# A two-layer kernel on one core: attention's first step computed at the end of the first layer, in shared tiles

**Profiler page.** One profiled execution on the slowest core, in us unless ns is written; L12 is line 12 of the kernel. 1 busy time (PEld: TensorE's weight loads), 2 busy tenths in 40 slices (PEclk: granted clock), 3 DMA queues, 4 the chain that ended last, 5 costly groups with the idle time before them and its releaser, 6 DMA issues.

```text
span 1250.7 us, 30127 instructions
## 1 busy us (share of the span) xinstructions
PE 1198.0 (96%) x6936; PEld 1031.7 (82%) x6936; DVE 982.6 (79%) x2212; ACT 746.3 (60%) x2002; POOL 954.3 (76%) x1120
## 2 busy tenths in 40 slices
PE   5987899999999999999999999999999999999887
PEld 3665788888888888888888888888888888888765
DVE  6544688888888888888888888888888888888757
ACT  4222666666666666666666666666666666666522
POOL 3666888878888888888888878888888888888425
PEclk9988999999999999999999999999999999999999
DMA  7785544444444444444444444444444444442003
GB/s 291 240 289 186 161 111 107 114 124 122 120 122 115 117 105 119 124 120 121 115 117 109 113 124 122 120 122 115 113 108 120 124 120 121 114 117 74 18 16 103
DMA packets 204073, 156.60 MB, mean 125 GB/s; under 512 B 157193, under 2 KB 157322, under 8 KB 203026
## 3 DMA queue, kind: packets, MB, share of 16 engines
q1 hardware_dynamic: 192098, 130.94, 38.2%
q0 software_dynamic: 8192, 16.79, 4.9%
q10 hardware_dynamic: 3760, 8.60, 1.8%
HBM read 145.73 MB, written 10.51 MB: 125 GB/s over the span
## 4 chain that ended last, share of the span: by engine, by line
PE 83%; POOL 3%; DVE 2%; issue 2%; ACT 1%; POOLq 0%; DVEq 0%; ACTq 0%
PE slot L916 17%; PE ring L885 11%; PE slot L161 7%; PE slot L159 6%; PE slot L160 6%; PE o_bank L159 6%; PE o_bank L160 6%; PE o_bank L161 6%; PE wo_bank L159 5%; PE wo_bank L161 5%; PE wo_bank L160 5%; PE ring L959 2%; POOL prob L1193 1%; POOL vraw L185 1%; PE slot L992 1%
## 5 line engine op out<-in xcount | busy, mean ns | idle before, releaser
L185 POOL DMA_INDIRECT vraw<-in_v_rows,rows x256 | 252.1, 985 | 115.7 <-issue 61.7
L1041 ACT CAST pt_hi<-ring 128x512 fp32r<-128x512 f32 x320 | 187.5, 587 | 196.4 <-PE ring L885 195.4
L1193 POOL TENSOR_SCALAR prob<-prob,rsum 128x640 f32<-128x640 f32 x256 | 228.3, 908 | 60.1 <-DVE rsum L1333 59.9
L1099 ACT ACTIVATE prob<-score,nbias,rms 128x640 f32<-128x640 f32 x256 | 236.4, 924 | 40.0 <-DVE nbias L1327 39.8
L1241 DVE TENSOR_TENSOR pt_lo<-ring,pt_hi 128x512 fp32r<-128x512 f32 x320 | 219.1, 685 | 48.5 <-ACT pt_hi L1041 48.4
L1323 DVE CUSTOM_DVE_ANT_0 score<-slot,mask 128x640 f32<-128x640 f32 x256 | 208.3, 814 | 4.1 <-ACT prob L1099 3.0
L885 PE MATMUL ring<-ident,prob 128*128 128x128 f32 x1280 | 191.9, 273 | 4.3 <-POOL prob L1193 4.2
L885 PEld LDWEIGHTS ring<-ident,prob 128*128 128x128 f32 x1280 | 157.1, 141 | 40.0 <-POOL prob L1193 5.1
L159 PE MATMUL slot<-w_hi,x1ts 128*128 (+1 forms) x512 | 178.0, 348 | 0.0
L161 PE MATMUL slot<-w_hi,x1ts 128*128 (+1 forms) x512 | 172.9, 338 | 0.0
L160 PE MATMUL slot<-w_lo,x1ts 128*128 (+1 forms) x512 | 172.4, 337 | 0.0
(11 more groups left out here) (189 smaller groups left out, 2639.6 us busy)
## 6 DMA issues: line engine op xcount, KB each, us to landing
x1ts<-x1t_scratch SPq DMA_DIRECT2D x64, 512.0 KB, 3.9
mask<-mask_scratch SPq DMA_DIRECT2D x64, 320.0 KB, 3.3
raw<-in_weights SPq DMA_DIRECT2D x63, 320.0 KB, 2.9
kraw<-in_k_pages SPq DMA_DIRECT2D x1024, 16.0 KB
rope<-rope_scratch SPq DMA_DIRECT2D x64, 256.0 KB, 3.0
wc<-in_adapter_w SPq DMA_DIRECT2D x8, 1024.0 KB, 6.2
x1t_scratch<-x1t ACTq DMA_DIRECT2D x8, 512.0 KB, 5.2
vraw<-in_v_rows,rows POOLq DMA_INDIRECT x256
```

What stands on the lines that cost most here:

```text
L185: nc.gpsimd.indirect_dma_start(vraw[:, c, :], None, t["v_rows"], bass.IndirectOffsetOnAxis(rows[:, c:c + 1], 0)).then_inc(s_v, 16)
L1041: nc.scalar.copy(pt_hi[u][:, :], ring[kt % 2][:, :]).then_inc(ev[f"pt_hi_out{kt}"], 1)
L1099: nc.scalar.activation(prob[i0][:, h, :], score[h % 2][:, :], ACT.Exp, bias=nbias[:, h:h + 1], scale=rms[i0][:, h:h + 1], accum_out=psum_r ...
L1193: last = nc.gpsimd.tensor_scalar(prob[i0][:, h, :], prob[i0][:, h, :], rsum[:, h:h + 1], 1.0, ALU.mult, ALU.mult)
```

**Old kernel.**

| | us |
|---|---|
| median of 3 timed runs | 1255.53 (1253.21 to 1256.09) |
| the profiled execution's own time | 1252.99 |
| its span in the profile | 1250.7 |
| PE busy | 1198.0 (96%) |
| PE weight loads busy | 1031.7 (82%) |
| DVE busy | 982.6 (79%) |
| POOL busy | 954.3 (76%) |
| ACT busy | 746.3 (60%) |

**Task.**

```python
# first layer
c = einsum('bij,bkj->bik', x, L0_cond_weight[adapter_ids])
y = einsum('bth,oh->bto', c, W_base) + b_base
z = einsum('bth,erh->bter', c, lora_A[active])
alpha = softmax(log(domain_prior[active] + EPS) + logits, axis=-1)   # logits of the router, from c
x1 = x + y + einsum('bteo,bte->bto', einsum('bter,eor->bteo', z, lora_B[active]) * 2.0, alpha)
# attention: 32 query heads, 8 key/value heads, D = 128, batch b
q = x1 @ Wq.T;  k = x1 @ Wk.T;  v = x1 @ Wv.T
q = rope(rmsnorm(q, q_norm_w), pos);  k = rope(rmsnorm(k, k_norm_w), pos)
k_all = concat([k_cache[block_table], k]);  v_all = concat([v_cache[block_table], v])
probs = softmax(where(valid, q @ k_all.T * SCALE, -1e30))
o = (probs @ v_all) @ Wo.T
# last: Hadamard rotation of o, fp8 rounding, product with weight_q, scales, bias
out = x1 + ffn(o)
```

**Change tried.** Attention's step FIRST moves, but for the gathers and the value split, from the second block to the end of the first: the rotary products, their sum, the mean squares and inverse roots, the scaled key, the query transposes and their split. The tiles it writes are now shared by both blocks and lie where the first layer's `w0`, `xt0`, `ct_hi0`, `ct_lo0` and second `yz` bank are. The transposes of batches 0 and 1 are written straight into `x1ts`, and their two reloads are gone. In step 8 the base product of batch 7 comes ahead of the LoRA term of batch 6, and the projections of batch 0 ahead of the transpose of batch 6; those of batch 1 follow step 9. On ScalarE's stream the stores of tables, `x1b` and `x1t` are issued after the copy of `zst` and not at the end of a step, and two more steps are unrolled. A memset of 128 x 1024 moves to the second block. The wait for the stores of even batches moves from the end of the first block to ScalarE's first exponential of step 1.

```diff
+def step_done(step):
+
+    return step + 2
+
+
+def rotate_queries(nc, src, table, qk_cos, qk_sin):
+
+
+    half = D // 2
+    by_head = lambda ap: ap.rearrange("p (h d) -> p h d", h=G)
+    wave = lambda at, n: table[:, at:at + n].unsqueeze(1).to_broadcast([128, G, n])
+    q_in, q_sin = by_head(src[:, 0:G * D]), by_head(qk_sin[:, 0:G * D])
+    nc.vector.tensor_tensor(by_head(qk_cos[:, 0:G * D]), q_in, wave(0, D), ALU.mult)
+    for lo, hi in ((0, half), (half, 0)):
+        last = nc.vector.tensor_tensor(q_sin[:, :, lo:lo + half], q_in[:, :, hi:hi + half], wave(D + lo, half), ALU.mult)
+    return last
...
+def rotate_key(nc, src, table, qk_cos, qk_sin):
+
+
+    half = D // 2
+    kc = src[:, G * D:(G + 1) * D]
+    nc.vector.tensor_tensor(qk_cos[:, G * D:(G + 1) * D], kc, table[:, 2 * D:3 * D], ALU.mult)
+    for lo, hi in ((0, half), (half, 0)):
+        last = nc.vector.tensor_tensor(qk_sin[:, G * D + lo:G * D + lo + half], kc[:, hi:hi + half],
+                                       table[:, 3 * D + lo:3 * D + lo + half], ALU.mult)
+    return last
...
+        xt = [shared.xt_even, sb("xt1", [128, CH * S])]
...
+        w0 = shared.front[:, :].rearrange("p (c n) -> p c n", c=CH)
...
+        ct_hi, ct_lo = ([even, sb(f"{n}1", [128, CH * S], F32R)] for n, even in (("ct_hi", shared.ct_hi), ("ct_lo", shared.ct_lo)))
...
+        yz = [shared.slot[1], shared.ring_pair]
...
+        def x1t_of(st, d):
+
+            return shared.x1t[st.value + d] if st.fixed and st.value + d < 2 else x1t[st.parity(d)]
...
-                if st.fixed and st.value == B - 2:
-                    for u in two:
-                        sp.wait_ge(s_st[u], 32)
-                        sp.dma_start(shared.x1t[u][:, :].bitcast(F32), flat(x1t_dram[u:u + 1])).then_inc(shared.s_x1t[u], 16)
...
-            sp.wait_ge(s_st[0], 16 * B)
...
+            for s in shared.s_x1t:
+                pe.sem_inc(s, 16)
...
+                def base_product():
+                    if st.fixed and st.value == 1:
+                        pe.wait_ge(s_w0_lo, CH)
+                    pe.wait_ge(ev["ct_lo_out"], st.past(-1))
+                    pe.wait_ge(ev["zs_out"], st.past(-3))
+                    pe.wait_ge(ev["base_out"], st.past(-3))
+
+                    for at, lo, done in ((512, L0HALF, "z_put"), (0, 0, "y_put")):
+                        split3(nc, yz[q][:, at:at + L0HALF],
+                               [((ct_hi[q][:, c * 128:(c + 1) * 128], ct_lo[q][:, c * 128:(c + 1) * 128]),
+                                 (w0_hi[:, c * L0COLS + lo:c * L0COLS + lo + L0HALF],
+                                  w0_lo[:, c * L0COLS + lo:c * L0COLS + lo + L0HALF])) for c in range(CH)],
+                               True, True).then_inc(ev[done], 1)
+
+                last_base = st.fixed and st.value == B
+                if last_base:
+                    base_product()
...
+                if st.has(-1, B) and not last_base:
+                    base_product()
+                if last_base:
+
+                    pe.wait_ge(ev["x1t_lo"], step_done(0))
+                    pe.wait_ge(ev["w_lo_a"], st.past(-1))
+                    pe.wait_ge(ev["base_out"], st.past(-2))
+                    pe.wait_ge(ev["zs_out"], st.past(-2))
+                    first_projections(nc, shared, 0).then_inc(ev["proj"], 1)
                 if st.has(-2, B):
                     pe.wait_ge(ev["x1_out"], st.past(-2))
                     for c in range(CH):
                         last = nc.tensor.transpose(xt_bank[:, c * 128:(c + 1) * 128],
                                                    x1[p][:, c * 128:(c + 1) * 128], ident[:, :])
                     last.then_inc(ev["x1t_put"], 1)
-                if st.fixed and st.value >= B:
-
-                    u = st.value - B
-                    pe.wait_ge(shared.s_x1t[u], 16)
-                    pe.wait_ge(ev["w_lo_a"], st.past(-1 - u))
-                    if u == 0:
-                        pe.wait_ge(ev["base_out"], st.past(-2))
-                        pe.wait_ge(ev["zs_out"], st.past(-2))
-                    else:
-                        pe.wait_ge(ev["c_out"], st.past(-2))
-                        pe.wait_ge(ev["ct_lo_out"], st.past(-2))
-                    first_projections(nc, shared, u).then_inc(ev["proj"], 1)
 
             run_steps(pe, 0, 4, B, END, body)
+
+            pe.wait_ge(ev["x1t_lo"], step_done(1))
+            pe.wait_ge(ev["c_out"], step_done(B - 1))
+            pe.wait_ge(ev["ct_lo_out"], step_done(B - 1))
+            first_projections(nc, shared, 1).then_inc(ev["proj"], 1)
+            pe.wait_ge(ev["qk_sum"], step_done(0))
+            pe.wait_ge(ev["base_out"], step_done(B - 1))
+            pe.wait_ge(ev["zs_out"], step_done(B - 1))
+            for h in range(G):
+                last = nc.tensor.transpose(shared.ring[1][:, h * S:(h + 1) * S], shared.qk_rot[:, h * D:(h + 1) * D], ident[:, :])
+            last.then_inc(ev["q_put"], 1)
...
+                if st.has(-2, B):
+                    j = st.number(lambda v: v - 2)
+                    act.wait_ge(ev["rope_out"], st.past(-2))
+                    act.wait_ge(ev["tab_out"], st.past(-2))
+                    st.hold()
+                    act.dma_start(flat(rope_dram[bass.ds(j, 1)]), rope[p][:, :]).then_inc(s_tab[p], 16)
+                    act.dma_start(flat(mask_dram[bass.ds(j, 1)]), mask[p][0:1, :]).then_inc(s_tab[p], 16)
+                if st.has(-3, B):
+                    j = st.number(lambda v: v - 3)
+                    act.wait_ge(ev["x1b_out"], st.past(-3))
+                    act.wait_ge(ev["x1t_hi"], st.past(-3))
+                    act.wait_ge(ev["x1t_lo"], st.past(-3))
+                    st.hold()
+                    act.dma_start(flat(x1b_dram[bass.ds(j, 1)]), x1b[q][:, :]).then_inc(s_st[q], 16)
+                    act.dma_start(flat(x1t_dram[bass.ds(j, 1)]), x1t_of(st, -3)[:, :].bitcast(F32)).then_inc(s_st[q], 16)
                 if st.has(0, B):
                     act.wait_ge(ev["c_done"], st.past())
                     act.wait_ge(ev["ct_put"], st.past(-2))
@@ -468,26 +528,28 @@
                 if st.has(-2, B):
                     act.wait_ge(ev["x1t_put"], st.past(-2))
 
-                    if not st.fixed or st.value >= 4:
+                    if not st.fixed or st.value >= 6:
                         act.wait_ge(s_st[st.parity(-4)], st.loads(-4, 2))
-                    nc.scalar.copy(x1t[p][:, 0:CH * S], xt_bank[:, :]).then_inc(ev["x1t_hi"], 1)
-                if st.has(-2, B):
-                    j = st.number(lambda v: v - 2)
-                    act.wait_ge(ev["rope_out"], st.past(-2))
-                    act.wait_ge(ev["tab_out"], st.past(-2))
-                    st.hold()
-                    act.dma_start(flat(rope_dram[bass.ds(j, 1)]), rope[p][:, :]).then_inc(s_tab[p], 16)
-                    act.dma_start(flat(mask_dram[bass.ds(j, 1)]), mask[p][0:1, :]).then_inc(s_tab[p], 16)
-                if st.has(-3, B):
-                    j = st.number(lambda v: v - 3)
-                    act.wait_ge(ev["x1b_out"], st.past(-3))
-                    act.wait_ge(ev["x1t_hi"], st.past(-3))
-                    act.wait_ge(ev["x1t_lo"], st.past(-3))
-                    st.hold()
-                    act.dma_start(flat(x1b_dram[bass.ds(j, 1)]), x1b[q][:, :]).then_inc(s_st[q], 16)
-                    act.dma_start(flat(x1t_dram[bass.ds(j, 1)]), x1t[q][:, :].bitcast(F32)).then_inc(s_st[q], 16)
-
-            run_steps(act, 0, 4, B, END + 1, body, s_spare)
+                    nc.scalar.copy(x1t_of(st, -2)[:, 0:CH * S], xt_bank[:, :]).then_inc(ev["x1t_hi"], 1)
+
+            run_steps(act, 0, 6, B, END, body, s_spare)
+            first = shared.slot[1]
+            act.wait_ge(ev["proj"], step_done(0))
+            nc.scalar.copy(shared.vn[0], first[:, WP - D:WP]).then_inc(ev["vn_out"], 1)
+            nc.scalar.activation(shared.sq[:, G * D:(G + 1) * D], first[:, G * D:(G + 1) * D], ACT.Square,
+                                 accum_out=shared.ssum[:, G:G + 1]).then_inc(ev["sq_k"], 1)
+            act.wait_ge(ev["q_parts"], step_done(0))
+            for h in range(G):
+                last = nc.scalar.activation(shared.sq[:, h * D:(h + 1) * D], first[:, h * D:(h + 1) * D], ACT.Square,
+                                            accum_out=shared.ssum[:, h:h + 1])
+            last.then_inc(ev["sq_out"], 1)
+            body(Step(act, END, END, s_spare))
+            act.wait_ge(ev["qk_sum"], step_done(0))
+            act.wait_ge(ev["rms_out"], step_done(0))
+            nc.scalar.activation(shared.k_rot, shared.qk_rot[:, G * D:(G + 1) * D], ACT.Copy,
+                                 scale=shared.rms[0][:, G:G + 1]).then_inc(ev["k_rot_out"], 1)
+            act.wait_ge(ev["q_put"], step_done(0))
+            nc.scalar.copy(shared.qt_hi, shared.ring[1]).then_inc(ev["q_hi"], 1)
...
+            nc.gpsimd.memset(shared.half_neg[:, :], -0.5).then_inc(s_half, 1)
...
```

(106 more changed lines are left out.)

1 line of the change is left out of this document (removed).

**Estimate beforehand.** TensorE and GpSimd take turns around the change, with GpSimd pacing after the boundary and DMA load limiting the first layer. 1255.5 - 4.2 + 4.3 - 4.8 gave about 1250.8 us, range 1246.0 to 1255.0.

**Outcome.** The edit hardly moved the run time (+0.46%).

| | us |
|---|---|
| median after, 5 timed runs | 1260.06 (1257.81 to 1261.61) |
| median before, 5 timed runs beside them | 1253.66 (1252.88 to 1256.09) |
| ratio after / before | 1.0046, 95% interval 1.0030 to 1.0062 |
| the profiled execution's own time, after | 1261.61 |
| its span | 1259.4 |

A forecast was written before the change was run, and what follows sets the result against it.

The forecast's parts named there:

- first layer, to the end of the last base product: First layer: shorter waits for stores and two 512 KB reloads off busy DMA queues win 4 to 5 us.
- new order, to the last `x1`: End of first layer: last LoRA product waits for batch 6's split behind the first projections, costing about 2 us.
- tail ahead of the boundary: End of first block: it now ends with the queries' split, adding transposes, a copy and a subtraction, some 2.3 us.
- behind the boundary, to the second group of gathers: GpSimd's path behind the boundary: 5.5 us before the first gather become a 0.95 us memset and issue, saving about 4.2 us.
- the earlier stores free ScalarE and give back 4 to 5 us: First layer: ScalarE's 4.15 us x1t store wait should go, TensorE's 2.96 us of zst waits shrink; with reloads 4 to 5 us.
- a shift of GpSimd's lead moves the end by as much: TensorE waits 3.94 us for GpSimd's probabilities, so shifting that moment moves the end equally, up to 3.94 us or slightly more.
- The way to the slower side: First layer stays load-bound, gives nothing back; serial tail delays boundary 3 us more than counted: 1258.5 us; slower chance 0.08.

**Why the prediction was wrong.**

The prediction was 1250.8 us, faster; the kernel is slower, 1260.06 against 1253.66 us.

**The main cause** is two parts of the change together: the new order of step 8 of the first layer (the base product of batch 7 ahead of the LoRA term of batch 6, and VectorE's `x1` of batch 6 behind the routing of batch 7), and the early stores on ScalarE, behind the copy of `zst` in every step. With both put back, and the rest of the change left in, the kernel took 1251.4 us (ratio to before 0.9969, interval 0.9955 to 0.9983, where the change had 1.0046): together they cost 0.77%, 9.7 us, where the rest of the change wins 0.31%, 3.9 us. Putting back either one is enough to take the slowdown away. With the order alone put back the kernel took 1253.1 us (0.9989, 0.9978 to 1.0000), with the four stores alone moved behind the router's exponential 1253.0 us (0.9989, 0.9978 to 1.0001), with the stores alone at the end of the step again 1255.3 us (1.0004, 0.9990 to 1.0018). In shares of about 1254 us, the new order costs 4.4 us with late stores and 7.2 us with early ones; the early stores cost 2.5 us in the old order and 5.3 us in the new. Each of these differences is uncertain by 2 to 2.5 us, so which of the two costs more, and whether they make each other worse, is not shown.

How they act shows in the trace. With the base product of batch 7 ahead of the LoRA term of batch 6, ScalarE's `zst` copy (the copy of the routed LoRA part that the LoRA product reads) waits for that base product. In ScalarE's stream the four stores and then the router's exponential of batch 7 stand behind it; VectorE makes `x1` of batch 6 behind that routing, and its transposes and split hold the last LoRA product. From the end of the base product to the last `x1` it takes 6.4 us in the kernel before and 11.0 us after. With the order put back it is 6.6 us.

Part of the slowdown goes with TensorE's lower clock, and no run separates it. Part of the last LoRA product and most of the projections of batch 1 ran at 1.2 GHz in the changed kernel and in the one that differs from it only behind the boundary (0.63 us a matmul of the projections), the two that take 1260 us, and at 2.4 GHz (0.39 to 0.40 us) in the profiles of the other six. The mean granted clock of an execution is 0.985 to 0.988 in the changed kernel and 0.986 to 0.992 in the kernel before. Whether the waits bring this about or chance does is not shown.

The exponential, whose logits lay ready from 96.83 us on, started at 100.66 us, behind a wait for `zt` of 5.58 us, four stores and a copy. The rule that ScalarE's queue is strictly first in, first out is stated in the Trainium skill, "PSUM — Partial Sum Buffer", section "Engine vs sequencer instructions". By that rule, the trace agrees.

The steps of the prediction, against the two traces:

| term | predicted | measured in the traces |
|---|---|---|
| first layer, to the end of the last base product | 4 to 5 us earlier (4.8 in the sum) | 2.3 us later (95.55 to 97.87) |
| new order, to the last `x1` | 2 us later | 4.6 us later (101.94 to 108.88, less 2.3) |
| tail ahead of the boundary | 2.3 us later | 3.2 us later (boundary 108.25 to 118.36, less 6.9) |
| behind the boundary, to the second group of gathers | 4.2 us less | 2.7 us less (125.89 to 133.26, 7.4 later, less 10.1) |
| sum | 4.7 us earlier | 7.4 us later |

The first row is uncertain by 2 to 3 us, as each trace has its own stretch at the lower clock in it: the granted clock is 0.57 from 90 to 95 us in the kernel before, in the base product, and 0.57 from 70 to 77 us in the changed one, where an adapter product took 6.48 us and not 3.60.

**That the earlier stores free ScalarE and give back 4 to 5 us: this step failed, with the wrong sign.** Against 4.8 us won in the sum, the early stores cost 5.3 us with the new order and 2.5 us with the old. The 4.15 us wait for a store did go. What was missed is what the stores themselves wait for. At the end of a step GpSimd's table and `x1b` of the step before are long done; behind the copy of `zst` they are not, since GpSimd comes to them late: once behind four gathers (54.16 to 59.16 us), once behind a wait of 8.40 us for the load of `x` (until 81.14 us). ScalarE stood for 7.89 us and 4.57 us ahead of the copies of two adapter products, and the exponential behind them. Moved alone in the kernel before, the stores made nothing faster: 1255.5 against 1255.6 us.

**That the new order costs 2 us: the direction was right, the size was less than half.** The prediction saw that the last LoRA product waits for the split of batch 6 behind the projections, and did not see that VectorE's `x1` of batch 6 was deferred behind the routing of batch 7, which itself waits for ScalarE. By the runs the order costs 4.4 us with late stores and 7.2 us with early ones.

**That 4.2 us go behind the boundary: right in mechanism, 1.5 us too large.** The 3.1 us of rotary sum and roots did leave GpSimd's path. But with them went the work under which a weight chunk's load, issued at the boundary, used to land: ScalarE waits 6.54 us for it ahead of the new keys' copy, TensorE starts the first scores 8.7 us behind the boundary (8.5 us before), and GpSimd idles 1.54 us ahead of the rotary sum. With that chunk's copy moved behind the keys, the idle time was gone and the second group of gathers came 1.5 us sooner behind the first; from the boundary to that group it was then 4.2 us less than before, as predicted, while the time stayed (1260.6 us).

**That the tail costs 2.3 us** was close: 3.2 us in the changed kernel, and 2.0 to 3.6 us over the six kernels that have attention's first step ahead of the boundary. Why these differ was not tested; in the changed kernel the first half of the queries' split starts 1.04 us behind the key's scaling, and not 0.31 as in the kernel with the stores behind the exponential, since the transposes came behind projections that ran at 1.2 GHz.

**That a shift of GpSimd's lead moves the end by as much** held roughly: the lead moved by 7.4 us and the time by 0.46%, 5.8 us, within what the executions spread.

**The way to the slower side**, given as 1258.5 us with a chance of 0.08, was that the first layer gives nothing back and the serial tail of projections, transposes and split costs 3 us more than counted. The first half of it held. The tail cost 0.9 us more, not 3, and the loss came from step 8 and the stores, so that its time came near the measured one by luck. The chance was also low for a sum of 4.7 us made of terms of over 4 us with both signs.

With order and stores put back, 0.31% is won. How much of it comes from the missing reloads, and how much from the first step ahead of the boundary, no run separates. In the trace of that kernel the last `x1` is 2.5 us earlier than before (99.45 against 101.94) and the second group of gathers 3.1 us; part of this can be the clock, granted at 0.57 from 90 to 95 us before and at 0.83 there.

**What to carry to other kernels.**

Before moving an instruction ahead in an in-order stream, list what it waits for and ask whether that is done at the new place; a cheap store or copy that was harmless at the end of a step becomes a barrier in its middle, for everything behind it. When a pipeline's last step is reordered, follow the whole cycle through all engines (product, copy, exponential, sum, transpose, split), not only the engine whose order changed. And when work moves ahead of a boundary, look for the loads it used to cover.

**What the runs showed of the hardware that I had not expected.**

TensorE's lower clock came at different places in executions of the same instructions. In the changed kernel's profile the granted clock is 0.57 from 70 to 77 us, after a stretch with TensorE busy 1.69 of 5 us, and an adapter product took 6.48 us there and not 3.60; in the kernel that differs from it only behind the boundary, it is 1.00 there and 0.57 from 89 to 97 us, after 0.45 us of work in 3 us, with the base product's matmuls at 0.47 us and not 0.31. The position of one row in the middle of the first layer (85.8 or 91.3 us for the last adapter product's transposes) therefore does not tell the cost of an edit; the first gathers behind the boundary (118.4 and 119.5 us) and the medians lie closer together.

A VectorE product of 128 x 16 elements took 1.43 us at 101.00 us and 0.17 us at 90.24 us. It ended at 102.43 us, as GpSimd's subtraction, begun at 100.83 us, ended at 102.39:

```profile
90.24 0.17 DVE L734 TENSOR_TENSOR alpha<-expl,times 128x16 f32<-128x16 f32 x1 [0.37 <-ACT expl L527]
...
100.83 1.56 POOL L588 TENSOR_TENSOR w_lo<-raw_a,w_hi 128x640 fp32r<-128x640 f32 x1 [3.47 <-ACT w_hi L523]
```

The Trainium skill, "SBUF — State Buffer", section "Who interferes with whom", states that a VectorE instruction with two SBUF inputs contends with a GpSimd instruction that reads SBUF for the ports they share, an exclusive lock, and that the order of issue decides which of the two blocks. By that rule, the trace agrees: the product, begun second, ended with the subtraction, and 1.26 us were added to the routing on the critical chain. The weight copy, which releases that GpSimd subtraction, stands right ahead of the exponential in ScalarE's stream. With the order put back alone, and with the stores moved back in either way, this product of step 8 took 1.43 us too; with both put back it took 0.54 us. It is no part of the slowdown by itself: in the kernel before it took 1.61 us in step 8, with `x1` of batch 6 already made.
